# Finished attention tiles turned on VectorE in 32 x 32 blocks, and the values' bias taken through the output weights once

### Which function is being tuned?

```python
xn = layernorm(x)                                  # 512 x 128 on each core
q, k, v = heads(xn @ Wq.T + bq), heads(xn @ Wk.T + bk), heads(xn @ Wv.T + bv)   # 16 heads of 8
rel = einsum('hld,lrd->hlr', q, dist_emb[clip(r - l, -64, 8) + 64])
attn = softmax((q @ k.T + rel) / sqrt(8))          # over all 512 keys
out = (attn @ v).reshape(512, 128) @ Wo.T + bo
s = xn @ Win + bin_                                # 64 columns
g = (relu(s[..., None] * W1 + b1) * W2).sum(-1) + b2
x = x + out + g @ Wout + bout
```

### What does the change do?

Before, ScalarE copied the finished bank to SBUF, TensorE turned it in four products, VectorE normalized it, TensorE turned it again, VectorE added the values' bias on the way out of PSUM, and TensorE applied the output weights. Now VectorE turns the bank itself, 32 x 32 block by block, from PSUM into `oblk`; it takes the reciprocal of the sums, normalizes, and turns the result in blocks again, which leaves features on the partitions in another order, one that the host puts into the output weights and the bias as well. The values' bias goes through the output weights in one product near the start; ScalarE copies its result, and GpSimd adds it to the row that goes onto the residual. The three events become BLOCKS, NORM and OUT, each a step earlier. The waits of TensorE for the events fall from three to one for each tile.

```diff
-SUMS, TURN, OUT = range(3)
+BLOCKS, NORM, OUT = range(3)
-        ev += [(done, SUMS, lt), (done + 1, TURN, lt), (done + 2, OUT, lt)]
+        ev += [(done - 1, BLOCKS, lt), (done, NORM, lt), (done + 1, OUT, lt)]
# GpSimd
+                nc.gpsimd.tensor_copy(bvb[:], col(COL_BV).broadcast_to([P, P])).then_inc(c_bvb, 1)
...
+                        pool.wait_ge(c_bvo, 1)
+                        nc.gpsimd.tensor_tensor(rows[:], rows[:], bvo[:], ALU.add).then_inc(c_rows, 1)
+                        pool.wait_ge(c_rows, 2)
# TensorE, values(lt, 0)
-                            pe.wait_ge(o_ev, 3 * lt)
+                            pe.wait_ge(o_ev, lt)
# TensorE, event
-                    if what == SUMS:
-                        for qd in range(4):
-                            if qd == 0:
-                                pe.wait_ge(o_free, i + 1)
...
-                            m = nc.tensor.transpose(to[:, qd * P:(qd + 1) * P], osb[:, qd * P:(qd + 1) * P], ident)
-                    if what == TURN:
...
-                        pe.wait_ge(o_ev, 3 * i + 1)
-                        m = nc.tensor.transpose(to[:, 0:P], onorm[:].rearrange("p h d -> p (h d)"), ident)
+                    if what == NORM and i == LT - 1:
+                        mlp(i)
                     if what == OUT:
-                        pe.wait_ge(o_ev, 3 * i + 2)
                         if i == 2:
                             pe.wait_ge(g_step, NG)
+                            pe.wait_ge(c_blk, i + 1)
                             for n in (0, 1, 2):
                                 mlp(n)
-                        m = nc.tensor.matmul(to[:, out_cols(i)], oT[:], lw[:, L_WO:L_WO + H], start=(i < 2), stop=True, skip_group_check=True)
+                        pe.wait_ge(c_oT, i + 1)
+                        nc.tensor.matmul(to[:, out_cols(i)], oT[:], lw[:, L_WO:L_WO + H], start=(i < 2), stop=True,
+                                         skip_group_check=True).then_inc(o_full, 1)
# TensorE, step 3
+                            pe.wait_ge(c_bvb, 1)
+                            pe.wait_ge(c_bqc, 4)
+                            nc.tensor.matmul(ps_b[:, 3, 0:H], bvb[:], lw[:, L_WO:L_WO + H], start=True, stop=True).then_inc(bvo_full, 1)
# VectorE, event
-                    if what == SUMS:
-                        sums = to.rearrange("p (h i) -> p h i", h=NH)
-                        nc.vector.reciprocal(rden[:], sums[:, :, D]).then_inc(s_rec, 1)
...
-                    if what == TURN:
-                        nc.vector.tensor_scalar(oT[:], to[:, 0:P], col(COL_BV), None, ALU.add).then_inc(o_ev, 1)
+                    if what == BLOCKS:
+                        dve.wait_ge(p_done, LT * (i + 1))
+                        nc.vector.transpose(oblk[:].rearrange("p b c -> p (b c)"), ps_o).then_inc(c_blk, 1)
+                    if what == NORM:
+                        dve.wait_ge(c_blk, i + 1)
+                        nc.vector.reciprocal(rden[:], oblk[:, :, D]).then_inc(s_rec, 1)
+                        dve.wait_ge(s_rec, i + 1)
+                        shape = [P, LT, P // 32, D]
+                        nc.vector.tensor_tensor(onorm[:].rearrange("p b a d -> p a b d"), oblk[:, :, 0:D].rearrange("p (a b) d -> p a b d", a=LT),
+                                                rden[:].rearrange("p (a b) -> p a b", a=LT).unsqueeze(3).broadcast_to(shape), ALU.mult).then_inc(c_norm, 1)
+                        dve.wait_ge(c_norm, i + 1)
+                        nc.vector.transpose(oT[:], onorm[:].rearrange("p b a d -> p (b a d)")).then_inc(c_oT, 1)
# ScalarE
+                act.wait_ge(bvo_full, 1)
+                nc.scalar.copy(bvo[:], ps_b[:, 3, 0:H]).then_inc(c_bvo, 1)
...
-                def take_sums(lt):
-                    act.wait_ge(p_done, LT * (lt + 1))
...
-                        nc.scalar.copy(osb[:, q:q + half], ps_o[:, q:q + half]).then_inc(o_free, 1)
```

More of the change, by code:

```diff
@@ L202, in build @@
         prob = sb("prob", [P, 2, LT, P // BQ, NH, BQ])
-        osb = sb("osb", [P, L])
+        oblk = sb("oblk", [P, LT * (P // 32), 32])
         rden = sb("rden", [P, NH])
-        onorm = sb("onorm", [P, NH, D])
+        onorm = sb("onorm", [P, P // 32, LT, D])
+        bvb = sb("bvb", [P, P])
+        bvo = sb("bvo", [P, H])
         oT = sb("oT", [P, P])
@@ L235, in build @@
         a_full, a_free, b_full, e_done = sem("a_full"), sem("a_free"), sem("b_full"), sem("e_done")
-        p_done, o_free, s_rec = sem("p_done"), sem("o_free"), sem("s_rec")
+        p_done, s_rec, c_blk, c_norm, c_oT, c_bvb, bvo_full, c_bvo = (sem(n) for n in ("p_done", "s_rec", "c_blk", "c_norm", "c_oT", "c_bvb", "bvo_full", "c_bvo"))
         w_full, w_free, o_full, o_ev = sem("w_full"), sem("w_free"), sem("o_full"), sem("o_ev")
@@ L248, in out_cols, with out_bank @@
             return slice(2 * P, 3 * P) if i == 2 else slice(0, P)
-        def event_bank(what, i):
-            return ps_o if i < LT - 1 else ps_b[:, what]
+        def out_bank(i):
+            return ps_o if i < LT - 1 else ps_b[:, 2]
         def load_diagonal(eng, a, x):
@@ L314, in _ @@
                 for n in range(LT):
-                    sp.wait_ge(o_ev, 3 * max(n, 2) + 3)
+                    sp.wait_ge(o_ev, max(n, 2) + 1)
                     sp.dma_start(out[n * P:(n + 1) * P], base[:, n]).then_inc(d_out, 16)
@@ L507, in event @@
                 def event(what, i):
-                    to = event_bank(what, i)
+                    to = out_bank(i)
                     def mlp(n):
                         o = L_WOUT + n // 2 * H
-                        nc.tensor.matmul(to[:, n * P:(n + 1) * P], gT[:, n % 2 * P:(n % 2 + 1) * P], lw[:, o:o + H],
-                                         start=(n == 0), stop=(n < 2), skip_group_check=True)
-                    if what == SUMS:
-                        for qd in range(4):
-                            if qd == 0:
-                                pe.wait_ge(o_free, i + 1)
-                            if qd == 2 and i == LT - 1:
-                                pe.wait_ge(o_free, i + 2)
-                            m = nc.tensor.transpose(to[:, qd * P:(qd + 1) * P], osb[:, qd * P:(qd + 1) * P], ident)
@@ L523, in event @@
-                    if what == TURN:
-                        if i == LT - 1:
-                            nc.tensor.matmul(event_bank(OUT, i)[:, out_cols(i)], gT[:, i % 2 * P:(i % 2 + 1) * P],
-                                             lw[:, L_WOUT + H:L_WOUT + 2 * H], start=True, stop=False, skip_group_check=True)
-                        pe.wait_ge(o_ev, 3 * i + 1)
-                        m = nc.tensor.transpose(to[:, 0:P], onorm[:].rearrange("p h d -> p (h d)"), ident)
+                        nc.tensor.matmul(to[:, out_cols(n) if n == LT - 1 else slice(n * P, (n + 1) * P)], gT[:, n % 2 * P:(n % 2 + 1) * P], lw[:, o:o + H],
+                                         start=(n in (0, LT - 1)), stop=(n < 2), skip_group_check=True)
@@ L537, in event @@
-                    m.then_inc(o_full, 1)
+                        pe.wait_ge(c_oT, i + 1)
+                        nc.tensor.matmul(to[:, out_cols(i)], oT[:], lw[:, L_WO:L_WO + H], start=(i < 2), stop=True,
+                                         skip_group_check=True).then_inc(o_full, 1)
                 def keep_busy(n, bank, cols=L):
@@ L600, in _ @@
                         pe.wait_ge(c_v, 1)
+                        pe.wait_ge(c_bvo, 1)
                         pe.wait_ge(c_bqc, 4)
@@ L655, in event @@
                 def event(what, i):
-                    dve.wait_ge(o_full, 3 * i + 1 + what)
-                    to = event_bank(what, i)
-                    if what == SUMS:
-                        sums = to.rearrange("p (h i) -> p h i", h=NH)
-                        nc.vector.reciprocal(rden[:], sums[:, :, D]).then_inc(s_rec, 1)
-                        dve.wait_ge(s_rec, i + 1)
-                        nc.vector.tensor_tensor(onorm[:], sums[:, :, 0:D], rden[:].unsqueeze(2).broadcast_to([P, NH, D]), ALU.mult).then_inc(o_ev, 1)
-                    if what == TURN:
-                        nc.vector.tensor_scalar(oT[:], to[:, 0:P], col(COL_BV), None, ALU.add).then_inc(o_ev, 1)
+                    if what == BLOCKS:
[4 more added lines that the diff above has]
+                        nc.vector.reciprocal(rden[:], oblk[:, :, D]).then_inc(s_rec, 1)
+                        dve.wait_ge(s_rec, i + 1)
+                        shape = [P, LT, P // 32, D]
[3 more added lines that the diff above has]
+                        nc.vector.transpose(oT[:], onorm[:].rearrange("p b a d -> p (b a d)")).then_inc(c_oT, 1)
                     if what == OUT:
+                        dve.wait_ge(o_full, i + 1)
+                        to = out_bank(i)
                         if i == 0:
@@ L823, in _ @@
                         mlp_relu(RELU0 + i // 2)
-                    if i % (2 * LT) == 0 and i > 0:
-                        take_sums(i // (2 * LT) - 1)
-                take_sums(LT - 1)
 def lay_out(a):
```

(5 more changed lines are left out.)

### Where does the old version spend its time?

One profiled execution on the slowest core, in us unless ns is written; L12 is line 12 of the kernel. 1 busy time (PEld: TensorE's weight loads), 2 busy tenths in 40 slices (PEclk: granted clock), 3 DMA queues, 4 the chain that ended last, 5 costly groups with the idle time before them and its releaser, 6 DMA issues.

```text
span 90.0 us, 4136 instructions; the slowest of 8 cores (88.1 to 90.0 us)
## 1 busy us (share of the span) xinstructions
PE 74.9 (83%) x1665; PEld 49.2 (55%) x1665; DVE 57.1 (63%) x122; ACT 54.1 (60%) x74; POOL 50.6 (56%) x52
## 2 busy tenths in 40 slices
PE   2999978467799999999888899898899977898530
PEld 1334454243254777577656676676656755777310
DVE  3287579929997956678797778879768532200130
ACT  2326878097999268694696756365674568674200
POOL 6960245999999999999978899960000000000000
PEclk9999999995555559999999999999999999999997
DMA  0828024672031000000000000000000000120001
GB/s 1 208 82 217 3 66 124 193 223 79 8 85 46 8 0 0 8 0 7 1 11 0 7 1 7 0 12 0 7 1 7 0 8 0 31 64 0 0 0 29
DMA packets 4161, 3.48 MB, mean 39 GB/s; under 512 B 816, under 2 KB 4016, under 8 KB 4144
## 3 DMA queue, kind: packets, MB, share of 16 engines
q1 hardware_dynamic: 3104, 2.30, 9.4%
q10 hardware_dynamic: 1040, 0.93, 3.8%
HBM read 2.23 MB, written 0.98 MB: 36 GB/s over the span
## 4 chain that ended last, share of the span: by engine, by line
PE 60%; DVE 13%; issue 11%; ACT 6%; DMA 3%; ACTq 2%; DVEq 0%
PE ps L492 13%; PE ps L400 11%; PE ps L542 8%; DVE mcol L732 7%; PE ps L418 6%; PE ps L465 5%; PE ps L478 5%; PE ps L453 5%; DMA keys_hi<-kh 3%; ACT prob L821 2%; DVE mrow L652 2%; ACTq L264 2%; PE ps L536 2%; PE ps L637 2%; DVE oT L664 1%
## 5 line engine op out<-in xcount | busy, mean ns | idle before, releaser
L732 DVE TENSOR_REDUCE mcol<-ps 128x1 f16<-128x512 f32 x64 | 41.5, 686 | 11.1 <-PE ps L418 10.8
L821 ACT ACTIVATE prob<-ps 128x1024 f32<-128x1024 f32 x32 | 32.4, 1025 | 18.4 <-PE ps L478 12.4
L492 PE MATMUL ps<-prob,vrow 128*16 128x128 f32 x512 | 16.9, 273 | 0.5 <-ACT prob L821 0.5
L400 PE MATMUL ps<-kh,bd 64*128 64x24 f16 (+32 forms) x126 | 14.5, 310 | 3.2 <-DVE mcol L732 2.6
L276 POOL TENSOR_TENSOR bq<-bqc,m4h 128x512 f16<-128x512 f16 x16 | 16.2, 1045 | 0.3 <-ACT bqc L784 0.3
L492 PEld LDWEIGHTS ps<-prob,vrow 128*16 128x16 f32 x512 | 12.3, 97 | 1.9 <-issue 0.8
L366 POOL TENSOR_TENSOR relu<-relu 128x1024 f32<-128x1024 f32 (+2 forms) x6 | 8.7, 1456 | 1.2 <-POOL relu L362 0.5
L465 PE MATMUL ps<-qbd,kst 64*128 64x64 f16 x224 | 8.8, 199 | 0.3 <-PE ps L465 0.3
L478 PE MATMUL ps<-bq,toep 128*128 128x64 f16 x182 | 8.7, 202 | 0.3 <-issue 0.3
L418 PE MATMUL ps<-toep,bq 128*32 128x76 f16 (+8 forms) x256 | 8.6, 220 | 0.0
L792 ACT ACTIVATE relu<-s_in,lw 128x256 f32<-128x256 f32 x16 | 8.6, 590 | 0.0
(11 more groups left out here) (86 smaller groups left out, 71.3 us busy)
## 6 DMA issues: line engine op xcount, KB each, us to landing
lw<-late SPq DMA_DIRECT2D x1, 440.0 KB, 4.2
base<-x SPq DMA_DIRECT2D x2, 128.0 KB, 3.4
qbd<-q_heads_hi SPq DMA_DIRECT2D x8, 32.0 KB
kst<-keys_hi ACTq DMA_DIRECT2D x4, 64.0 KB, 2.6
qbd<-mrow SPq DMA_DIRECT2D x16, 1.0 KB
out<-base SPq DMA_DIRECT2D x4, 64.0 KB, 1.6
traw<-toep_raw SPq DMA_DIRECT2D x1, 224.0 KB, 3.0
ew<-early ACTq DMA_DIRECT2D x1, 203.5 KB, 3.2
```

The lines of the kernel that those rows point to most:

```text
L400: nc.tensor.matmul(ps[:, bank, k0:k1], w, kh[rows64, off + k0:off + k1], start=(k0 == 0), stop=True, skip_group_check=True, tile_position= ...
L492: m = nc.tensor.matmul(ps_o[32 * (h % 4):32 * (h % 4) + VW, h // 4 * P:(h // 4 + 1) * P], vrow[:, rt, h], prob[:, lt % 2, rt, :, h], start ...
L732: nc.vector.tensor_reduce(mcol[:, k // GC, u % 2, s, u // 2:u // 2 + 1], ps[:, PLAN["max", 2 * k + n][0]], AX_X, ALU.max, negate=True).the ...
L821: nc.scalar.activation(dst, src, ACT.Exp, scale=SCALE).then_inc(e_done, 1)
```

### What were the times without the change?

| what | value |
|---|---|
| time, median of 2 runs | 93.33 us (93.17 to 93.48) |
| time of the profiled execution | 92.05 us |
| its span, slowest core | 90.0 us |
| TensorE products busy | 74.9 us (83%) |
| VectorE busy | 57.1 us (63%) |
| ScalarE busy | 54.1 us (60%) |
| GpSimd busy | 50.6 us (56%) |

### What was expected?

The prediction took a chain without overlap to set the end, and VectorE's maxima to gate TensorE's next step. Gains of 1.1 (end), 0.6 (after the third tile) and 0.3 us (first two tiles) gave 91.3 us, range 90.3 to 92.7.

### Did it help?

Slower: a run takes 2.1% more time than it did.

| | before | after |
|---|---|---|
| time, median of the runs | 93.11 us (91.98 to 93.74) | 94.75 us (94.02 to 95.62) |
| ratio, with its 95% interval | 1 | 1.0214 (1.0163 to 1.0266) |
| profiled execution | 92.05 us | 94.40 us |
| its slowest core's span | 90.0 us | 92.9 us |

The kernel became 2.1% slower, where it was forecast to become 2% faster. The page after: engines (PE is TensorE, PEld its weight loads, DVE VectorE, ACT ScalarE, POOL GpSimd), and the busy tenths and clock in 40 slices.

What follows compares the result with a forecast made beforehand.

Steps and rivals of the forecast that it cites:

- The duration of the multiply: Normalizing a finished tile on VectorE: 0.29 us, taken from the residual sum of that size.
- The way to a slower kernel: Block turn takes 1.4 us; VectorE's added 1.3 us in each of three middle tiles holds back the maxima: 94.1 us.
- The end: From the last product of values to the residual sum's end: 2.9 us in place of 4.01, 1.1 us gained.
- After the third tile: Fewer TensorE waits give back 0.6 us of ScalarE's 0.82 us hole before an exp; the rest returns as another wait.
- The first two tiles: Nearly even trade of TensorE work against about 0.6 us more on VectorE: 0.15 us gained per tile, 0.3 in all.
- The sum: Whole kernel: gains of 1.1, 0.6 and 0.3 us make 2.0 us, so 91.3 us.
- The start: Near the kernel's start, the bias product, its copy and the addition fall into idle time and cost nothing.

### Why was the prediction wrong?

It forecast 91.3 us; the measured time is 94.75 us, 1.0214 (1.0163 to 1.0266) of the kernel before. The main cause is one operand's place. VectorE's multiply that normalizes a finished tile, 128 x 128, used to read the turned tile from PSUM and the reciprocals of the sums from SBUF; now it reads both from SBUF. At the first finished tile GpSimd is in a multiply of 3.6 us on SBUF, and VectorE's multiply, 0.29 us elsewhere, stands for 1.26 to 2.68 us until that one ends. TensorE waits behind it, and on six of the eight cores its granted clock then falls from 2.4 to 1.2 GHz for several microseconds. With only the 16 reciprocals of the first tile put into PSUM, the changed kernel took 92.12 us, 0.9826 (0.9728 to 0.9925) of the kernel before: the same change is 1.7% faster once that wait is gone. And the kernel before, given one extra multiply with both inputs in SBUF at that place, took 1.0226 (1.0121 to 1.033) of its time; with one of the two inputs in PSUM it did not change (1.0038, 0.9979 to 1.0096).

The Trainium skill, page "SBUF — State Buffer", section "Who interferes with whom", states this rule: a VectorE instruction with two SBUF inputs contends with a GpSimd instruction that reads SBUF, since its second input comes through a read interface that the two share, and whoever is first holds it for the whole instruction. By that rule the pair of extra multiplies should part as it did: 1.56 to 2.75 us with two inputs in SBUF, 0.27 us with one. GpSimd's long multiply kept its 3.6 us in each case.

Point by point:

- **The duration of the multiply.** The prediction took 0.29 us for it, as for the residual sum of that size, and counted the first two tiles as 0.15 us gained each, with no wait of the multiply in them. That residual sum reads one input from PSUM. The step that failed is this one: a duration was carried over from an operation with the same shape but other memories, without asking what GpSimd was doing at that time. In the changed kernel it measured 0.29 us in three tiles and 1.26 to 2.68 us in the first, and the stretch from the first to the second tile grew by 1.1 to 4.8 us.
- **The way to a slower kernel.** The prediction had one, 94.1 us, near the measured time, but for another reason: VectorE's block turn would take 1.4 us in three tiles and hold back TensorE. The block turn took 0.71 us. The number came near by luck; the mechanism was another.
- **The clock.** It was in no term. Between the first and the second tile the two cores whose clock held needed 16.0 us, 1.1 more than the 14.92 before; the six whose clock fell needed 17.8 to 19.7. Their multiply also waited longer. By the estimate of wait and remainder, the wait itself is 1.4 to 2.4 us of their loss and the fallen clock 1.4 to 2.4: about half each. The same working for the kernel before with the added multiply leaves at most 1.2 us for the clock. On core 0 TensorE was busy 1.97 of the 4.00 us from 44 to 48; its clock, 1.00 until 44 us, was 0.50 from 48 to 52 and 1.00 again from 56. The Trainium skill, page "TensorE: Matmul & The Clock Gate", Part 1, calls the clock binary, 1.2 or 2.4 GHz, released by TensorE's own activity. The 0.50 and 1.00 of these windows agree with that.
- **The end.** From the last product of values to the end of the residual sum, 2.9 us were forecast in place of 4.01, a gain of 1.1; it took 3.22, a gain of 0.8. The form was right and the size a little off: the output product took 0.67 us in place of 0.46, and the page shows the clock at 7 and 5 tenths in the last two slices, where it was 9 and 7.
- **After the third tile.** 0.6 us were forecast, from a hole of 0.82 us before one of ScalarE's exps, with the rest coming back as a wait for later scores. The stretch went from 11.49 to 10.88 us, 0.6 less. That was right, and for the reason given: the hole is gone, and a wait of 0.69 us stands before the next exp.
- **The first two tiles.** Apart from the wait, 0.15 us of gain were forecast for each. With the first tile's reciprocals in PSUM the stretch from first to second tile took 14.93 us against 14.92: even, not a gain. TensorE waits 0.93 us for the maxima behind the block turn there, which may be what eats the time its products gave back; no run parts the two.
- **The sum.** With the first tile's reciprocals in PSUM, 1.7% of about 93.5 us were gained, about 1.6 us (the interval allows 0.7 to 2.5), near the 2.0 forecast. The two gains read in the traces, 0.8 and 0.6 us, make 1.4. The wait was missing from the sum, and the 0.3 us for the first two tiles was not found. From 0.9826 to 1.0214 the wait and what follows it cost 3.9%, more than the 2.3% that the added multiply cost the kernel before; why it is more was not taken apart.

What stays open:

- The version with each of GpSimd's long multiplies cut in four kept the clock between 40 and 60 us too and cut the first tile's multiply to at most 0.91 us, but took 93.70 us, not 92.1. Its second tile's multiply took 0.29 to 0.87 us, as did the second tile's in the version with the first tile's reciprocals in PSUM, so this does not explain the difference.
- There is a later fall of the clock, between 76 and 84 us. It shows on one core of the changed kernel, on two of the version with GpSimd's multiplies cut, and on two of the version with the reciprocals in PSUM, and on none of the eight cores of the kernel before, nor of its two versions with an added multiply. Where it fell, the third tile's block turn to the fourth's took 12.06 to 12.11 us, elsewhere 10.67, so 1.4 us are lost; in both of these versions the slowest core of the execution was one of these. On core 2 of the changed kernel TensorE was busy 1.06 of the 2.00 us before the fall, with no wait over 0.6 us. The cause was not tested.
- The start was not taken apart. The first finished tile is turned at 41.2 us on the mean of the eight cores, where it was copied at 40.7; the prediction put the bias product, its copy and the addition near the start at nothing.

### What carries over to other kernels?

When work moves from PSUM to SBUF on VectorE, list for each two-input operation where both inputs lie, and look in the timeline at what GpSimd runs at that moment: here an operation of 0.29 us stood for up to 2.75 us, until a GpSimd multiply of 3.6 us ended. Keeping even a tiny operand (here 16 columns of reciprocals) in PSUM took the wait away; cutting GpSimd's instructions in four only shortened it, to at most 0.91 us. And price a wait of TensorE twice: its length, and what the clock costs if it falls afterwards; in the changed kernel the two were about equal.

### What did the runs show of the hardware that was not expected?

- The multiply reads two SBUF inputs and waits, while its neighbours on VectorE with one SBUF input do not: in the first tile on core 0, during GpSimd's 3.61 us multiply, the reciprocal from SBUF took 0.23 us, and the SBUF to SBUF block turn of 128 x 128, during GpSimd's next operation, 0.31 us.
- A 32-bit block turn of 128 x 512 out of PSUM takes 0.71 us, hardly more than a maximum over the same shape (0.68), and one of 128 x 128 in SBUF 0.31 us.
- Two cores whose multiply took 1.26 and 1.49 us lost 1.1 us up to the second tile, and kept the clock. Two others in the same execution, at 2.62 and 2.68 us, lost 4.6 and 4.8 us, with a clock that fell.
- In the version with the first tile's reciprocals in PSUM, the second tile's multiply took 0.87 us behind a GpSimd operation of 0.73 us that had started 0.01 us earlier (60.04 and 60.05, core 0). Where it started 0.07 us ahead of that operation (59.27 and 59.34, core 5), it took 0.29 us, and the GpSimd operation 0.81 us.
